# One-hot compares that add the partition's number themselves, and an earlier dense part in a recommendation tower

### What is the reference?

```python
e = jnp.stack([tbl_0[ids[:, 0]], ..., tbl_25[ids[:, 25]]], axis=1)      # (2048, 26, 128)
combined = jnp.concatenate([e, r_dense_x[:, None, :]], axis=1)          # 27 vectors of 128
interact = jnp.einsum('bfd,bgd->bfg', combined, combined)
z = interact[:, triu_i, triu_j]                                         # 351 products
h = jnp.concatenate([z, r_dense_x], axis=1)                             # 479
h = jnp.maximum(h @ W_top1 + b_top1, 0.0)                               # 512
h = jnp.maximum(h @ W_top2 + b_top2, 0.0)                               # 256
y = h @ W_top3
```

### What does the change do?

The shift of the ids by the partition's number goes, on VectorE (`build`, for the later superblocks) and on ScalarE (`drain_ids`, for the first). Each compare adds the partition's number, read from the one-column tensor `minus_row`, and compares in the same instruction. In the last superblock the dense part of tile 14's first layer stands ahead of the transposes of tile 15's rows instead of behind four groups of them.

```diff
-        ids_shifted = sem("ids_shifted")
...
                     gram(s, phase, 0, (7,))
-                    for g in range(3):
-                        rows_fill(s, 1, g)
-                    rows_fill(s, 1, 3)
                     tile_dense(phase, 0, 0)
                     tile_dense(phase, 0, 1)
+                    for g in range(4):
+                        rows_fill(s, 1, g)
                     wait_drained(pe, s, ROWT[1][DENSE_GROUP])
                     tile_dense(phase, 1, 1)
...
-                act.activation(ids_all[:, g].rearrange("p j c -> p (j c)")[:, 0:n], fillp[bank][:, 0:n], ACT.Identity,
-                               bias=minus_row[:, :]).then_inc(bank_drained[bank], 1)
+                copy(ids_all[:, g].rearrange("p j c -> p (j c)")[:, 0:n], fillp[bank][:, 0:n]).then_inc(bank_drained[bank], 1)
...
                     dve.wait_ge(ids_spread[k // HALF], spreads_until(s) * 16)
-                    numbers = ids_half_of(k // HALF).rearrange("p k c -> p (k c)")
-                    dve.tensor_scalar(numbers, numbers, minus_row[0:RP, :], None, ALU.add).then_inc(ids_shifted, 1)
-                    dve.wait_ge(ids_shifted, (s - 1) * 2 + k // HALF + 1)
...
                             last = dve.tensor_scalar(onehot[:, m % HOTS, c, at], ids_all[0:RP, g, j, at],
-                                                     float(half * CH // 2 + c), None, ALU.is_equal)
+                                                     minus_row[0:RP, :], float(half * CH // 2 + c),
+                                                     ALU.add, ALU.is_equal)
...
+            dve.wait_ge(rows_numbered, 1)
             build(0, 0, (0, 1))
```

### What does the profiler show before the change?

One profiled execution on the slowest core, in us unless ns is written; L12 is line 12 of the kernel. 1 busy time (PEld: TensorE's weight loads), 2 busy tenths in 40 slices (PEclk: granted clock), 3 DMA queues, 4 the chain that ended last, 5 costly groups with the idle time before them and its releaser, 6 DMA issues. The chain is left out here.

```text
span 381.1 us, 10329 instructions
## 1 busy us (share of the span) xinstructions
PE 362.8 (95%) x3020; PEld 350.8 (92%) x3020; DVE 254.2 (67%) x1262; ACT 237.3 (62%) x697; POOL 270.9 (71%) x289
## 2 busy tenths in 40 slices
PE   6899989999997999989998999999999999989897
PEld 4778979999997999989998999989999899989896
DVE  6799868668767567547685567666674577851345
ACT  5455587766765576655767467656767558656652
POOL 5777777777777777777777777777777777777500
PEclk9999999999999999999999999999999999999999
DMA  8974413422231322314131222313132231212100
GB/s 225 244 160 120 118 51 91 135 65 77 67 85 50 78 64 70 76 56 93 51 91 53 64 82 63 85 51 91 52 77 67 62 87 52 65 51 58 50 2 1
DMA packets 23139, 30.31 MB, mean 80 GB/s; under 512 B 12307, under 2 KB 16091, under 8 KB 23083
## 3 DMA queue, kind: packets, MB, share of 16 engines
q0 software_dynamic: 9024, 18.50, 18.8%
q1 hardware_dynamic: 6963, 7.17, 7.3%
q10 hardware_dynamic: 7096, 3.99, 3.5%
HBM read 29.59 MB, written 0.05 MB: 78 GB/s over the span
## 5 line engine op out<-in xcount | busy, mean ns | idle before, releaser
L417 POOL DMA_INDIRECT rows<-in_tbl,gather_ids x282 | 270.1, 958 | 88.2 <-issue 85.7
L975 DVE TENSOR_SCALAR onehot<-ids_all 125x128 fp32r<-125x128 f16 (+1 forms) x960 | 161.6, 256 | 42.4 <-PE lookp L464 38.5
L766 ACT ACTIVATE gram_sb<-gramp 27x104 f32<-27x104 f32 x490 | 121.8, 249 | 68.1 <-PE gramp L538 61.6
L538 PE MATMUL gramp<-features 128*123 128x104 f32 x992 | 122.3, 268 | 2.0 <-ACT features L766 1.8
L538 PEld LDWEIGHTS gramp<-features 128*123 128x123 f32 x992 | 116.1, 187 | 2.5 <-issue 2.5
L464 PE MATMUL lookp<-onehot,table_hi 125*128 125x256 f32 x512 | 91.6, 301 | 0.3
L464 PE MATMUL lookp<-onehot,table_lo 125*128 125x256 f32 x512 | 82.5, 284 | 0.0
L464 PEld LDWEIGHTS lookp<-onehot,table_hi 125*128 125x128 f32 x512 | 70.3, 192 | 2.3 <-DVE onehot L975 1.8
L464 PEld LDWEIGHTS lookp<-onehot,table_lo 125*128 125x128 f32 x512 | 71.0, 191 | 0.2
L982 DVE STREAM_TRANSPOSE gram_sb<-gram_sb 128x832 f32<-128x832 f32 (+2 forms) x18 | 17.1, 948 | 41.5 <-issue 29.5
L766 ACT ACTIVATE features<-lookp 128x512 f32<-128x512 f32 x32 | 26.2, 865 | 19.1 <-PE lookp L464 18.8
(11 more groups left out here) (116 smaller groups left out, 321.2 us busy)
## 6 DMA issues: line engine op xcount, KB each, us to landing
rows_by_row<-in_tbl SPq DMA_DIRECT2D x768, 0.5 KB
rows<-in_tbl,gather_ids POOLq DMA_INDIRECT x282, 2.5
ids_all<-ids_dram ACTq DMA_DIRECT2D x8, 250.0 KB
features<-in_tbl SPq DMA_DIRECT2D x4, 448.0 KB
ids_all<-ids_dram ACTq DMA_DIRECT2D x8, 125.0 KB
rows<-in_tbl SPq DMA_DIRECT2D x2, 448.0 KB
rows<-in_r_dense_x ACTq DMA_DIRECT2D x14, 64.0 KB
stage<-in_W_top SPq DMA_DIRECT2D x1, 512.0 KB, 4.0
```

The source lines that it names most:

```text
L417: pool.indirect_dma_start(rows[:, t, SLOTS.index(f), :], None, tables[f], bass.IndirectOffsetOnAxis(ap=gather_ids[:, s * 2 + t, f:f + 1], ...
L538: last = pe.matmul(bank[0:GW, q * 4 * GC:(q + 1) * 4 * GC], quad.rearrange("d j f -> d (j f)")[:, 0:GW], quad[:, :, 0:GC], start=True, sto ...
L766: return act.activation(o, i, ACT.Copy)
L975: last = dve.tensor_scalar(onehot[:, m % HOTS, c, at], ids_all[0:RP, g, j, at], float(half * CH // 2 + c), None, ALU.is_equal)
```

### What were the times without the change?

| | before |
|---|---|
| median of 3 runs | 383.22 us (382.44 to 383.53) |
| profiled execution | 382.98 us |
| its span | 381.1 us |
| PE (TensorE) busy | 362.8 us, 95%, 3020 matmuls |
| DVE (VectorE) busy | 254.2 us, 67%, 1262 instructions |
| ACT (ScalarE) busy | 237.3 us, 62%, 697 instructions |
| POOL (GpSimd) busy | 270.9 us, 71%, 289 instructions |
| granted TensorE clock | 1.0 |

### Did it help?

New time over old: 1.0067, so slower.

The changed kernel takes 385.62 us (median of 7 runs, 385.02 to 386.89) where the kernel before takes 383.22 us (7 runs): 2.40 us more, a ratio of 1.0067 with a 95% interval of 1.005 to 1.0084. The profiled execution took 386.87 us, with a span of 385.0 us. It is one of the upper three of the seven runs (four lie between 385.0 and 385.6 us), so the two profiles stand 3.9 us apart, more than the medians.

A forecast was written before the change was run, and what follows sets the result against it. The prediction took GpSimd's unbroken gathers to bound the kernel: 383.2 us, less 2.1 for the removed shifts, plus 0.1 for the moved dense part, gives about 381.2 us, 8 times in 10 between 379.6 and 384.0.

The forecast's parts named there:

- What sets the pace: GpSimd starts 282 gathers from 4 to 360 us, never waiting for a buffer; TensorE's row transposes wait for them.
- that the new compares would not hold GpSimd up: Compares run beside gathers of normal length in the kernel before, so no loss on GpSimd was expected from them.
- The way to the other side: VectorE compares 60 ns longer cost 58 us, 15 over idle time; if a third reaches TensorE, about 386 us (slower: 0.19).
- The shifts' side effect: Each of 14 VectorE shifts might lengthen a GpSimd gather 0.30 us, 4.2 us in all; half, 2.1 us, is regained.
- The moved dense part: At the last tile, it fills TensorE's 0.79 us wait for rows but gains about nothing; at worst transposes start 0.1 us late.

### Why was the prediction wrong?

**What sets the pace: right.** The prediction took GpSimd's unbroken row of 282 gathers for what sets the time, not TensorE, busy 95% of the span. In eight kernels the execution time was 23.2 to 24.1 us more than the start of the last gather, wherever between 357.3 and 364.6 us that lay. With the longer compares put into the first superblock alone, TensorE came 3.7 us late out of its first lookups, and the kernel still took 382.62 us against 383.57: the delay was taken up by TensorE's waits for rows, which fell from 7.8 to 3.9 us.

**The step that failed: that the new compares would not hold GpSimd up, since the compares of the kernel before ran beside gathers of normal length.** Those did (70 of the 76 gathers that lay beside them took less than 0.975 us), but they read one tensor; the new ones also read a one-column tensor, and beside them about half of the gathers grow. This is the main cause of the outcome. With every compare reading a column of zeros, the shifts kept and nothing else changed but the memset that makes the column, the kernel took 386.28 us against 382.63 (ratio 1.0096, 1.0063 to 1.0128): a compare went from 256 to 306 ns and 86 gathers instead of 14 took 0.975 to 1.08 us. With the second operation but a constant in place of the column it took 383.61 us against 383.57, and the compares 256 ns. So the column costs, not the addition. In the profiled execution of the changed kernel 83 gathers took 0.975 to 1.08 us, each of them at least in part beside compares, and GpSimd's last gather starts 4.25 us later; that execution was 3.9 us longer than the profiled one before, more than the 2.40 us between the medians. Why a gather grows beside such a compare was not shown: no run made the compares longer without the column, and the traces show only which gathers grow and beside what.

The Trainium skill, page "SBUF — State Buffer", section "Who interferes with whom", says that VectorE in a two-port mode contends with GpSimd, and that an instruction with at most one input in SBUF, outside those modes, does not. No run here shows in which mode a compare ran. Compares with a constant left most gathers beside them at 0.94 us, but where they followed copies without a pause a gather took up to 1.92 us; beside those with a column 72 of 142 gathers took 0.975 us or more.

**The way to the other side: the time nearly right, the path not.** The prediction let a compare grow by 60 ns and the kernel end at about 386 us, by way of VectorE running out of idle time and TensorE waiting for it. The compare grew by 50 ns, VectorE's idle time ahead of the compares fell from 42.4 to 24.1 us without running out, and TensorE's weight loads waited 6.4 us for one-hot rows instead of 1.8. But the run with the new compares in the first superblock alone shows that such lateness can be taken up, and the one with the new compares in the later superblocks alone (388.01 against 383.57 us) has the whole loss with only 0.6 us of that waiting for the new compares. The loss came over GpSimd. That 386 us lies so near the measured 385.62 is luck.

**The shifts' side effect: the size right in this kernel, but neither fixed nor separate.** The prediction expected 2.1 us back from GpSimd without the shifts, taking half of 14 times what one of them cost. In the trace of the kernel before, the gathers beside the 14 shifts do lie 2.1 us above the usual length (0.75 us of it at the first shift, where a memset runs too), and with the shifts replaced by a mere wait, and compares as before, the kernel took 380.89 us against 382.63, 1.74 us less. But the half was a guess, and the sum depends on where in a gather each shift falls: with the shifts kept and the column read it was 0.4 us. And with the shifts left out and no wait in their place the kernel took 387.09 us against 383.57, since the compares then followed the packing's copies without a pause and gathers beside them took up to 1.92 us. The prediction saw the shift's cost and not that the wait behind it let GpSimd in. In the changed kernel, which has no wait there either, that second loss doesn't show: only 4 gathers are over 1.08 us. Why not is open.

**The moved dense part: as predicted, by the trace alone.** It stands where TensorE waited 0.79 us for the last tile's rows; the wait for the dense rows' copy grows from 0.31 to 1.19 us, and from the first transpose to the end it is 24.8 us as before. No run moved it by itself.

Together: 3.65 us more for the column and 1.74 less for the shifts would make 1.9 us more, where the change measured 2.40, within the intervals. That the two add up is not shown: with the column read, the shifts had little left to give back (0.4 us), and the new compares in the later superblocks, with the shifts gone, cost 4.44 us. What is shown is that the column by itself costs enough for the outcome (2.4 to 4.9 us by its interval), and the prediction gave it the size zero.

### What carries over to other kernels?

Find out which engine never waits: here it was GpSimd, 71% busy, whose DMA starts follow each other at 1.25 us without a gap that another engine caused. Whatever that engine's neighbours do must be priced by what it does to that engine, above all where an instruction gets a new operand, even one of a single column. Fewer instructions are not less work: 14 instructions were saved, and 960 made longer. And an instruction that goes may take with it a pause that another engine needed: without the shifts and their wait the kernel with plain compares took 387.09 us, with a wait alone 380.89.

### What did the runs show of the hardware?

- A VectorE compare of 125x128 elements that adds a constant ahead of the comparison costs no more than a plain one (252 ns mean for both); with the addend read from a one-column tensor it costs 300 ns.
- Beside such compares with a column about half of the gathers issued by GpSimd took 0.975 us or more (72 of 142 in the changed kernel, 63 of 133 with a column of zeros), against 6 of 76 beside plain ones; those that grew took 1.02 us on average instead of 0.94.
- A gather beside copies and plain compares that followed each other without a pause took up to 1.92 us, and a wait between copies and compares (a pause of about 0.1 us) brought it back to 0.94 us: 387.09 us against 380.89 for the kernel, in two calls whose kernel before took 383.57 and 382.63 us. The Trainium skill, "SBUF — State Buffer", section "Who interferes with whom", has the side that comes first holding the shared pair "for the whole instruction". Here a gather that began 0.06 us after the start of the first compare ran on past the first eight; whether one hold outlasted an instruction or each instruction took the pair anew, the traces don't show.
- A VectorE instruction that lengthens a gather in one kernel need not in another: the gathers beside the same 14 shifts lay 2.1 us above the usual length in the kernel before and 0.4 us with the column of zeros.
